# Forgetting layer: where Silu's weights wait, how units and preparation are spread, the last lead turn, and activation tables loaded by hand

**Trace summary.** The page is one execution under the profiler, slowest core; times in us unless marked ns, Lnnn a source line. Parts: engine busy times, 40 slices in busy tenths (PEclk is TensorE's granted clock), DMA queues, the critical chain, the costliest instruction groups (busy, mean ns, idle before and its releaser), DMA issues.

```text
span 956.6 us, 11303 instructions; the slowest of 8 cores (946.0 to 956.6 us)
## 1 busy us (share of the span) xinstructions
PE 804.2 (84%) x3902; PEld 413.1 (43%) x3930; DVE 583.9 (61%) x1714; ACT 301.8 (32%) x528; POOL 344.3 (36%) x250
## 2 busy tenths in 40 slices
PE   6889776666878999889999988868879989999862
PEld 3456345555657434344433433334323344344431
DVE  1776689999996573753342456378768433532367
ACT  2343521111110011012343452364435654233323
POOL 0002578888897571841000500200000014434113
PEclk9999979988989999999999999989889989999776
DMA  8101400000000500003000040142040000000200
GB/s 258 30 1 45 149 1 1 1 2 1 1 1 1 189 1 0 1 1 114 1 0 1 20 87 1 25 78 48 1 150 2 1 1 1 0 1 0 88 0 6
DMA packets 16484, 31.34 MB, mean 33 GB/s; under 512 B 4911, under 2 KB 13344, under 8 KB 15008
## 3 DMA queue, kind: packets, MB, share of 16 engines
q1 hardware_dynamic: 15660, 30.52, 11.2%
q0 software_dynamic: 768, 0.10, 0.1%
HBM read 28.71 MB, written 1.70 MB: 32 GB/s over the span
## 4 chain that ended last, share of the span: by engine, by line
PE 55%; DVE 26%; issue 7%; POOL 4%; ACT 4%; DMA 2%; SPq 0%; POOLq 0%; DVEq 0%; ACTq 0%
PE banks L1438 6%; PE banks L1453 5%; DVE work L883 5%; PE banks L2232 4%; DVE late_weights L2073 3%; PE banks L2233 3%; PE banks L2276 3%; DVE work L921 3%; PE banks L1874 3%; PE banks L1852 3%; PE banks L1833 2%; DVE work L914 2%; PE banks L1088 1%; PE banks L629 1%; PE banks L1318 1%
## 5 line engine op out<-in xcount | busy, mean ns | idle before, releaser
L987 POOL TENSOR_TENSOR work<-work 128x1024 f32<-128x1024 f32 x64 | 141.7, 2245 | 7.5 <-ACT work L808 6.4
L2073 DVE TENSOR_REDUCE late_weights<-banks 128x1 f32<-128x512 f32 (+3 forms) x192 | 95.4, 549 | 25.3 <-PE banks L1835 13.7
L1899 ACT ACTIVATE work<-banks 128x1024 f32<-128x1024 f32 (+3 forms) x96 | 73.9, 811 | 77.9 <-PE banks L1854 54.2
L883 DVE SCALAR_TENSOR_TENSOR work<-banks,work 128x1024 f32<-128x1024 f32 x64 | 76.8, 1211 | 14.4 <-PE banks L694 14.0
L2197 POOL DMA_DIRECT2D work<-late_weights x24 | 12.7, 534 | 192.7 <-DVE late_weights L2070 139.1
L236 POOL TENSOR_TENSOR rstd<-variance_eps,constants 128x4 f32<-128x4 f32 (+1 forms) x17 | 17.0, 998 | 175.5 <-DVE variance_eps L220 175.3
L694 PE MATMUL banks<-work 128*128 128x512 bf16 x112 | 37.8, 411 | 49.0 <-DVE work L883 45.9
L629 PE MATMUL banks<-constants,work 128*128 128x128 f32 x512 | 73.9, 293 | 4.1 <-DVE expert_weights L897 4.0
L1438 PE MATMUL banks<-xT,expert_weights 128*128 128x512 f32 x136 | 74.1, 628 | 2.6 <-ACT work L1504 2.6
L1504 ACT ACTIVATE work<-banks,expert_weights 128x512 f32<-128x512 f32 x68 | 46.2, 686 | 94.7 <-PE banks L1438 94.6
L629 PEld LDWEIGHTS banks<-constants,work 128*128 128x128 f32 x512 | 65.4, 153 | 20.5 <-issue 11.4
(11 more groups left out here) (332 smaller groups left out, 1545.2 us busy)
## 6 DMA issues: line engine op xcount, KB each, us to landing
expert_weights<-in_e_w SPq DMA_DIRECT2D x2, 2176.0 KB
late_weights<-in_t_tw SPq DMA_DIRECT2D x1, 2048.0 KB, 9.2
work<-split_q SPq DMA_DIRECT2D x32, 64.0 KB
expert_weights<-in_t_tw SPq DMA_DIRECT2D x1, 2048.0 KB, 7.5
work<-split_k SPq DMA_DIRECT2D x8, 192.0 KB
expert_weights<-in_e_wg SPq DMA_DIRECT2D x1, 1152.0 KB, 7.2
expert_weights<-in_e_wu SPq DMA_DIRECT2D x1, 1152.0 KB, 10.0
expert_weights<-in_e_wd SPq DMA_DIRECT2D x1, 1152.0 KB, 12.0
```

Of the source, the lines that this page charges most:

```text
L883: dve.scalar_tensor_tensor(out=weights, in0=net.pairs[(2, 0)[h % 2]][:, :], scalar=8.0, in1=weights, op0=ALU.is_gt, op1=ALU.mult).then_inc ...
L987: pool.tensor_tensor(out=e, in0=bc(fx[:, h, :], 2, PKEYS), in1=bc(ed[:, PH + h, :], 1, PKEYS), op=ALU.mult).then_inc(net["p_pairs"], 1)
L1899: act.activation(self.e[:, n % 2, 2 * pair:2 * pair + 2, lo:GW], net.pairs[2 + pair][:, :].rearrange("p (q t) -> p q t", q=2)[:, :, lo:GW] ...
L2073: dve.reduce_max(self.m[:, r, 2 * it + half, h:h + 1], bank[:, 0:width], AX.X).then_inc(net["f_unit_read"], 1)
```

**Starting point.**

| what | value |
|---|---|
| time, median of 3 runs | 958.24 us (957.34 to 959.45) |
| profiled execution | 958.45 us, span of its slowest core 956.6 us |
| spans of the 8 cores | 946.0 to 956.6 us |
| TensorE busy | 804.2 us (84%) |
| VectorE busy | 583.9 us (61%) |
| ScalarE busy | 301.8 us (32%) |
| chain that ended last | TensorE 55%, VectorE 26%, issue 7%, GpSimd 4%, ScalarE 4%, DMA 2% |

**Task.**

```python
def _L2_attn_ref(x, Wq, Wk, Wv, Wo, Wf):
    q = (x @ Wq).reshape(b, n, h, hd).transpose(0, 2, 1, 3)    # 16 heads of 8
    k = (x @ Wk).reshape(b, n, h, hd).transpose(0, 2, 1, 3)
    v = (x @ Wv).reshape(b, n, h, hd).transpose(0, 2, 1, 3)
    log_f = jax.nn.log_sigmoid(x @ Wf).transpose(0, 2, 1)
    c = jnp.cumsum(log_f, axis=-1)
    scores = jnp.einsum('bhid,bhjd->bhij', q, k) * scale
    scores = scores + c[..., :, None] - c[..., None, :]
    scores = jnp.where(causal, scores, NEG)
    attn = jax.nn.softmax(scores, axis=-1)
    out = jnp.einsum('bhij,bhjd->bhid', attn, v)
    return out.transpose(0, 2, 1, 3).reshape(b, n, d) @ Wo
...
x = _layernorm(x + _L1_ffn_ref(...))     # GeluExperts: Gelu, gates by softmax
x = _layernorm(x + _L2_attn_ref(...))    # Forgetting
x = _layernorm(x + _L2_ffn_ref(...))     # SiluExperts: its weights are loads5
```

**Change tried.** Silu's weights (`loads5`) wait on `f_mrows1` at 48 x 3, which is reached when the maxima of block 5 have landed, in place of the turn of block 5. The last lead turn moves from position 32 to 33 of the Gelu experts. `DUE` gets other numbers between steps 6 and 14. In VectorE's loop the units of a step go ahead of the preparation of group 1, and the copy of the values moves from step 5 to 4. ScalarE's tables are loaded by `preload_act_table_set`; the first softplus has one load ahead of Exp and one behind Ln, the second has none, since Exp and Ln are in one table that is loaded ahead of the layer.

```diff
@@ -10,6 +10,8 @@
 U32 = mybir.dt.uint32
 ALU = mybir.AluOpType
 ACT = mybir.ActivationFunctionType
+TABLES = {"exp": "exp_and_others", "exp and ln": "natural_log_exp_and_others", "gelu": "gelu_and_others",
+          "gelu tanh": "gelu_apprx_tanh_and_others", "silu": "silu_and_others", "sqrt": "sqrt_and_others"}
 AX = mybir.AxisListType
 
 
...
@@ -730,13 +734,18 @@
         self.sim_act(act, 0)
         self.sim_act(act, 1)
         self.index_act(act, 0)
+        act.preload_act_table_set(TABLES["exp"])
         self.exp_act(act, 0)
+        act.preload_act_table_set(TABLES["gelu tanh"])
         for i in range(self.FIRST, self.DOWNS):
             self.gelu_act(act, i)
             if self.sim_after(i):
                 self.sim_act(act, self.sim_after(i))
             if i == self.TOTAL:
+                act.preload_act_table_set(TABLES["exp"])
                 self.total_act(act, 0)
+                act.preload_act_table_set(TABLES["gelu tanh"])
+        act.preload_act_table_set(TABLES["exp"])
         self.factors_act(act, 0)
         self.turned_act(act, 0)
         self.sim_act(act, 3)
...
@@ -1322,8 +1332,10 @@
 
         net, E = self.net, self.experts
         k = slice(g * GT, (g + 1) * GT)
+        act.preload_act_table_set(TABLES["exp"])
         act.wait_ge(net["gate_shifted"], self.done(g))
         act.activation(self.weights[:, k, 0:E], self.logit[:, k, 0:E], ACT.Exp).then_inc(net["gate_exp"], 1)
+        act.preload_act_table_set(TABLES[self.table])
 
     def act_turned(self, act, g):
 
...
@@ -1571,7 +1583,7 @@
     DECAY, MAXIMA, ROWS = 64, 96, P
 
     LEAD, DELAY = 34, 3
-    DUE = ((4, 34), (6, 54), (10, 71), (14, 104), (21, 137), (28, 170), (35, 199), (36, 200))
+    DUE = ((4, 34), (6, 54), (8, 64), (10, 78), (14, 104), (21, 137), (28, 170), (35, 199), (36, 200))
     SCALES = (float(FD) ** -0.5, 1.0)
 
     LEAD_BANKS, RING_BANKS, PV_BANK, LAST_BANK = (2, 3, 0), (1, 0, 3), 2, 3
...
@@ -1584,10 +1596,10 @@
     GELU_PE = {10: ("project",), 15: ("values",)}
     GELU_ACT = {12: ("cast0", "abs"), 14: ("cast1", "softplus"), 16: ("cast2", "f0"), 18: ("f1",), 20: ("f2",)}
     GELU_DVE = {13: ("rest0",), 15: ("rest1", "scan"), 17: ("sub0", "values"), 19: ("sub1",)}
-    GELU_UNITS = {**{c: (2, 2) for c in range(24, 32)}, 32: (1, 1)}
+    GELU_UNITS = {**{c: (2, 2) for c in range(24, 32)}, 32: (1, 0), 33: (0, 1)}
     MAIN_PE = {1: ("forth",), 2: ("project",), 4: ("values",)}
     MAIN_ACT = {1: ("xT",), 3: ("cast0", "abs"), 4: ("cast1", "softplus"), 5: ("cast2", "f0"), 6: ("f1",), 7: ("f2",)}
-    MAIN_DVE = {3: ("rest0",), 5: ("values", "rest1", "scan"), 6: ("sub0",), 7: ("sub1",)}
+    MAIN_DVE = {3: ("rest0",), 4: ("values",), 5: ("rest1", "scan"), 6: ("sub0",), 7: ("sub1",)}
 
     def __init__(self, net):
         self.net = net
...
@@ -1890,6 +1902,7 @@
     def act(self, act, ch):
 
         net = self.net
+        act.preload_act_table_set(TABLES["exp and ln"])
         for n, (r, (g, s, j)) in enumerate(self.order):
             lo = max(0, j - 4 * g) * P
             for pair in range(2):
...
@@ -1927,8 +1940,12 @@
         elif part == "softplus":
             za = self.decay[g]
             act.wait_ge(net["f_decay_part"], 2 * g + 1)
+            if g == 0:
+                act.preload_act_table_set(TABLES["exp and ln"])
             ch.link(act.activation(za, za, ACT.Exp, scale=-1.0))
             act.activation(za, za, ACT.Ln, bias=1.0).then_inc(net["f_decay_part"], 1)
+            if g == 0:
+                act.preload_act_table_set(TABLES["gelu"])
         elif part[0] == "c":
             k = int(part[-1])
             for i, name in enumerate("qk"):
...
@@ -1977,11 +1994,11 @@
         done = self.LEAD
         for n in range(self.STEPS):
             upto = self.due[n]
-            for part in self.MAIN_DVE.get(n, ()):
-                self.prepare_dve(dve, ch, 1, part)
             for u in range(done, upto):
                 self.unit_dve(dve, ch, u)
             done = upto
+            for part in self.MAIN_DVE.get(n, ()):
+                self.prepare_dve(dve, ch, 1, part)
             if self.slot_ended(n):
                 self.norm_slot(dve, ch, n - 2)
             if n == self.OUT + 2:
...
@@ -2640,7 +2658,6 @@
                 e = E3 - self.HELPED[m] + i
                 act.activation(self.scaled[:, m, i, :], tw[:, e, :], ACT.Copy, scale=self.g[:, e:e + 1]) \
                    .then_inc(net["t_scaled"], 1)
-        act.activation(self.warm, self.gb1, ACT.Gelu_apprx_tanh)
         act.wait_ge(net["t_bias"], 1)
         for c in range(C3):
             act.wait_ge(net["t_up"], c + 1)
...
@@ -2768,7 +2785,7 @@
             forget.send_splits(sp, 1)
             forget.stack_keys_round1(sp, 1)
             forget.stack_queries_round1(sp, 1)
-            sp.wait_ge(net["f_unit_read"], forget.turns[5] + 1)
+            sp.wait_ge(net["f_mrows1"], 48 * 3)
             for dst, src in loads5:
                 load(sp, "w5_loaded", dst, src)
             sp.wait_ge(net["out_ready"], LN[6])
```

More of the change, by code:

```diff
@@ L1274, with __init__ @@
     STEPS = 6
-    def __init__(self, net, arena, turned, experts, keep, renorm, nth, logit_banks, turn_banks):
+    def __init__(self, net, arena, turned, experts, keep, renorm, nth, logit_banks, turn_banks, table):
+        self.table = table
         self.net, self.experts, self.keep, self.renorm, self.nth = net, experts, keep, renorm, nth
@@ L1415, in __init__ @@
         a = Arena(net.work)
-        self.gates = Gates(net, a, a, E1, 3, None, 0, (6, 2), (7, 3))
+        self.gates = Gates(net, a, a, E1, 3, None, 0, (6, 2), (7, 3), "gelu")
         self.h = a.take(3, GW)
@@ L2220, in __init__ @@
         a = Arena(net.work)
-        self.gates = Gates(net, a, w, E2, 2, 1e-20, 1, (1, 2), (1, 3))
+        self.gates = Gates(net, a, w, E2, 2, 1e-20, 1, (1, 2), (1, 3), "silu")
         self.spread = a.take(3, GW)
@@ L2460, in act @@
         net = self.net
+        act.preload_act_table_set(TABLES["sqrt"])
         net.layer_start(act, 6)
@@ L2600, in __init__ @@
         self.xq = a.take(OUT_W)
-        self.warm = a.take(1)
         self.mine = net.mine
```

**After the run.** Run time went down by 1.5%.

| | before | changed |
|---|---|---|
| time | 958.82 us median of 4 | 945.57 us median, lowest 942.70 us |
| ratio of the times | | 0.9854, 95% interval 0.9829 to 0.9879 |
| spans of the 8 cores, median | 951.2 us | 936.5 us |
| span of the slowest core | 956.6 us | 942.8 us |

The ratio of 0.9854 stands for 14 us of 958.8 us (11.6 to 16.4 us by its interval).

What follows compares the result with a forecast made beforehand. Bound at each block's first scores by the chain unit, turn, copy, send, scores. Terms 5.7 + 1 + 1.3 + 3 + 1.7 = 12.7 us, less 1.5; 958.2 - 11.2 = 947.0 us, range 942.5 to 952.5.

Steps and rivals of the forecast that it cites:

- The send, 5.7 us: Forgetting layer, sixth send of maxima: with Silu's weights held until it lands, 7.72 us falls to about 1.6 us.
- 1 us of clock behind it: TensorE's matmuls after its stop for the sixth send run at the lower clock; perhaps 1 us more saved.
- That the weights can start later at no cost: Silu's weights are first read at about 780 us, some 70 us later, so nothing new waits.
- The lead turn, 1.7 us: TensorE waits 2.25 us for the split at the last lead turn; moved behind the next down projection, about 1.7 us saved.
- The first softplus, 1.3 us: The table load between Exp and Ln goes, 1.28 us, in a stretch where TensorE waits for ScalarE.
- The second softplus and the order, 3 us: Two table loads go, 2.56 us, and units fill VectorE's idle 1.76 us; overlapping VectorE's other work, together about 3 us.
- the units brought forward: Units (78 instead of 71 by step 10) might wait for second group's late splits: 13 us stalls, about 960 us; slower 0.03.
- The deduction of 1.5 us: Taken off the gain, since the stretches after it are bound by the vector engine's reductions, which aren't fewer.

**Why the prediction was right, and where its terms were off.**

**Main cause.** The largest part of the gain is that 3.5 MB of Silu's weights no longer start together with the sixth block's maxima, three transfers of 4 KB that TensorE stands still for. With the weights' wait changed alone the kernel took 951.94 us (ratio 0.9940, 5.7 us of the 14 us) and the stretch from that send to the next fell from 27.3 us to 20.9 us, the same 6.4 us as in the whole change. With the weights moved to start with the seventh block's maxima, the changed kernel lost 5.6 us and the stretch behind that send grew from 21.7 us to 26.6 us.

**The send, 5.7 us, and 1 us of clock behind it.** The forecast said that the landing would fall from 7.72 us to about 1.6 us. It is 1.6 us on all cores with the wait changed alone. 6.7 us were forecast for it, 6.4 us are gone. The mechanism held, and so did the share of the clock: on one core five idle microseconds were followed by five at 0.50 of the full clock, and with the wait changed it stayed at 1.00. That the sizes met is partly luck. TensorE's wait was read on one core, where it was 5.82 us; on the eight cores it was 3.4 to 5.9 us, 4.6 us in the median. The clock behind it was put at 1 us and cost, by what the stretches lost beyond the wait, 1.4 to 2.9 us. One was too large and the other too small.

**That the weights can start later at no cost.** Held: they land within 12 us of their start, some 50 us before their first use, and the Silu experts take 108.7 us (108.9 us before).

**The lead turn, 1.7 us.** This is TensorE's wait for the split ahead of the last turn in the Gelu experts. The term was mis-sized, and the direction was right. With that turn alone moved one position on, the Gelu experts' second group got 3.4 us shorter. The wait fell from 2.25 us to 0.54 us, which is the 1.7 us, and another 1.7 us came from one stretch at the low clock that every core paid before, five behind this wait and three behind the first softplus. The forecast counted that kind of cost for the send and left it out here. It isn't always saved: in this group one of eight cores paid it in the changed kernel, and two and four of eight in two variants of it that have the same code there.

**The first softplus, 1.3 us.** This is one table load of 1.28 us fewer, in the part of the decay that is computed inside the Gelu experts. Right for the whole change: the Gelu experts' second group fell by 4.7 us, which is 3.4 us of the lead turn and 1.3 us of the load. With the tables alone it fell by 2.9 us, since on six of eight cores neither the softplus nor the old wait was then followed by the low clock.

**The second softplus and the order, 3 us.** The reading was that VectorE's units stand behind the scan, and the scan behind ScalarE's loads. That held for the block it was read at: the stretch from the first scores to block 2's send fell by 3.6 us. Left alone, the tables gave 1.4 us there and the order with its spread 3.8 us, so they overlap. What the forecast missed is that a send some four microseconds earlier leaves while the queries and keys of the second group are still being stacked: with order and spread changed alone it took 4.9 to 6.3 us to land and the next stretch gave back 4.1 us; in the changed kernel it took 3.5 to 4.1 us and the next stretch gave back 1.6 us. No run moved the stacking by itself, but over four kernels the landing grew with the share of the DMA engines busy behind the send. It is the same kind of collision as the main cause, made by the change itself, and again part of it is clock: the changed kernel's next stretch has 13.8 us on the two cores whose granted clock stays at 1.00, as long as before, and 15.0 to 16.7 us on the six at 0.80 to 0.89. And the forecast took the units brought forward as a risk only. They were a gain: with the old numbers of their spread put back into the changed kernel, two stretches grew by 4.5 us, since block 3's turn is then due one step later and the clock is low on more cores.

**The deduction of 1.5 us.** It was made because VectorE's reductions aren't fewer, as a sum for all that comes back. The measured give-back is 1.6 us behind block 2's send, so the size fits, but by luck: what came back was a slower landing and the low clock behind it, not VectorE's work.

**The sum.** 11.2 us and 947.0 us were forecast; the measured time is 945.57 us and the ratio stands for 14 us. The measured time lies inside the range. The missing 2 to 3 us are the low clock in the Gelu experts (1.7 us) and the stretch from block 4's send to block 5's, which nothing was forecast for (1.5 us). That one is clock as well: in all kernels it takes 24.0 us on cores with a mean clock of 0.95 or more and 25.4 to 25.9 us on the others, and the new spread puts most cores among the first.

**What to carry to other kernels.**

Before starting a large load, look for small transfers on the path that share its moment, and let it wait for their landing, not for the compute step that triggers them. Work put earlier moves its transfers too, so check what the DMA engines do at the new moment. Price a wait of TensorE with the matmuls behind it, read it on all cores and not on one, and expect such parts to add up to less or more than each alone.

**What the runs showed of the hardware that was not expected.**

- A wait of the same length did not always lower the clock. In the kernel before, 2.25 us of idle TensorE were followed by the low level on five cores and by full clock on the three that had paid for it some 47 us earlier, so all eight took 93.3 us for that group of experts. With one table load fewer ahead (1.3 us) and the wait unchanged, six cores fell at neither place (90.4 us) and two at both (93.7 us). What decides it stays open.
- The clock behind a wait can cost as much as the wait. When the weights started with the seventh block's maxima, a core at a granted clock of 1.00 waited 1.93 us and lost 2.1 us; one at 0.88 waited 3.67 us and lost 6.2 us.
- Transfers of 4 KB are slow beside a small background, too: beside some 75 to 80 GB/s of many small pieces (DMA share 0.64 to 0.77 in the 5 us behind the send) the last of three landed in 4.9 to 6.3 us in place of 1.7 to 2.1 us, nearly as late as beside 320 GB/s of weights (5.7 to 8.2 us).
